# Two-layer modulated transformer: order of the modulation blocks, products and constants in the first attention

### Which function is being tuned?

```python
x = L0_attn_x
mod = (_silu(L0_c) @ L0_wmod).reshape(L0_c.shape[0], 6, 1, -1)
sa, ca, ga, sb, cb, gb = (mod[:, 0], mod[:, 1], mod[:, 2], mod[:, 3], mod[:, 4], mod[:, 5])
ga = (2 * (ga >= 0) - 1) * jnp.maximum(jnp.abs(ga), 0.25)
gb = (2 * (gb >= 0) - 1) * jnp.maximum(jnp.abs(gb), 0.25)
h = _layernorm(x, axis=-1) * (1 + ca) + sa
x = x + ga * _L0_attn_ref(h, L0_attn_Wq, ...)
h = _layernorm(x, axis=-1) * (1 + cb) + sb
x = x + gb * _L0_ffn_ref(h, L0_ffn_gate_weight, ...)
...
```

### What was edited?

The synchronous queue issues blocks 2, 3 and 4 ahead of the residual rows, and block 5 behind them. TensorE makes products 2 and 3 together behind turn -2 (before: 2 behind turn -2, 3 behind turn -1), and products 4 and 5 inside turn 1, after the scores of tile 1 (before: behind turn 0). VectorE takes products 2 and 3 behind turn -1 as before, scales the output weights behind turn 0 (before: -1), takes products 4 and 5 behind turn 1 (before: 0), and prepares the similarity behind turn 3 and the constants behind turn 5 (before: both behind turn 0).

```diff
@@ sync
                 sp.dma_start(xa[:, 0:1], x[:, 0:1]).then_inc(xa_first, 16)
                 sp.dma_start(xa[:, 1:NB], x[:, 1:NB]).then_inc(xa_in, 16)
-                mod_load(2)
+                for j in range(2, 5):
+                    mod_load(j)
                 sp.dma_start(x_res[:], x).then_inc(x_in, 16)
-                for j in range(WMB, 6):
-                    mod_load(j)
+                mod_load(5)
@@ tensor, in turn(), after the scores of s
+                    if s == 1:
+                        mod_row(4)
+                        mod_row(5)
@@ tensor
                 def behind(m):
-                    for j in {-2: (2,), -1: (3,), 0: (4, 5)}.get(m, ()):
-                        mod_row(j)
+                    if m == -2:
+                        mod_row(2)
+                        mod_row(3)
@@ vector, in behind(m)
                     elif m == -1:
                         mod_ready(2)
                         mod_ready(3)
+                    elif m == 0:
                         weights_ready()
-                    elif m == 0:
+                    elif m == 1:
                         mod_ready(4)
                         mod_ready(5)
+                    elif m == 3:
                         similarity_ready()
+                    elif m == 5:
                         constants_ready()
```

### Where does the old version spend its time?

How to read it: one execution, slowest core, us unless ns; L and a number is a source line. 1 busy time by engine, 2 the same in 40 slices (tenths; PEclk the granted TensorE clock), 3 DMA queues, 4 the chain that set the end, 5 groups by cost and what they waited for, 6 DMA issues and landing times. The chain is left out here.

```text
span 2160.6 us, 38662 instructions
## 1 busy us (share of the span) xinstructions
PE 1998.2 (92%) x11188; PEld 1312.1 (61%) x11189; DVE 1002.3 (46%) x3238; ACT 742.0 (34%) x1747; POOL 732.0 (34%) x668
## 2 busy tenths in 40 slices
PE   5899867999999999999999389999889999999998
PEld 3577543555555555555555156666558878788786
DVE  2577668234565322222222266766644543443422
ACT  0233227222222222222222067777643332232222
POOL 1244310455555555545554454545401011011000
PEclk8999879999999999999999689999999999999999
DMA  9123433698888878888887311000011122121220
GB/s 328 43 69 104 156 102 94 153 228 204 192 194 193 196 175 219 222 215 198 206 220 179 82 34 34 25 13 5 30 49 59 61 76 69 59 78 58 78 69 20
DMA packets 107160, 258.55 MB, mean 120 GB/s; under 512 B 25520, under 2 KB 29232, under 8 KB 106928
## 3 DMA queue, kind: packets, MB, share of 16 engines
q1 hardware_dynamic: 64496, 160.69, 23.3%
q0 software_dynamic: 35552, 88.63, 20.4%
q10 hardware_dynamic: 7008, 7.87, 1.0%
HBM read 196.55 MB, written 59.54 MB: 119 GB/s over the span
## 5 line engine op out<-in xcount | busy, mean ns | idle before, releaser
L1262 PE MATMUL bank<-arena 128*128 x1272 | 439.3, 489 | 1.4 <-ACT arena L1303 0.9
L1215 POOL DMA_INDIRECT x_sum<-route,arena x158 | 254.4, 1610 | 186.4 <-DVE route L1379 146.8
L1262 PEld LDWEIGHTS bank<-arena 128*128 128x128 f32 x1272 | 229.6, 190 | 131.7 <-issue 5.8
L1279 PE MATMUL bank<-arena 96*128 x632 | 298.8, 595 | 2.6 <-issue 2.4
L1226 POOL DMA_INDIRECT arena<-h_moe,arena x158 | 155.7, 985 | 219.5 <-DVE arena L1373 211.0
L2031 PE MATMUL bank<-x_hi,w_hi 128*128 128x512 f32 x512 | 201.5, 394 | 6.0 <-DVE x_lo L2160 6.0
L1366 DVE SCALAR_TENSOR_TENSOR arena<-arena,bank 128x192 f32<-128x192 f32 x159 | 66.1, 416 | 301.8 <-ACT arena L1298 301.1
L2031 PE MATMUL bank<-x_lo,w_hi 128*128 128x512 f32 x512 | 203.2, 397 | 0.0
L2031 PE MATMUL bank<-x_hi,w_lo 128*128 128x512 f32 x512 | 202.0, 395 | 0.0
L1298 ACT ACTIVATE arena<-bank 128x192 f32<-128x192 f32 x159 | 52.8, 332 | 357.8 <-PE bank L1262 357.8
L1279 PEld LDWEIGHTS bank<-arena 96*128 96x128 f32 x632 | 107.2, 190 | 81.4 <-issue 81.1
(11 more groups left out here) (345 smaller groups left out, 3498.4 us busy)
## 6 DMA issues: line engine op xcount, KB each, us to landing
arena<-in_moe_up SPq DMA_DIRECT2D x64, 768.0 KB, 6.3
ffn_arena<-in_ffn_up SPq DMA_DIRECT2D x61, 512.0 KB, 3.4
arena<-in_moe_down SPq DMA_DIRECT2D x64, 384.0 KB, 7.6
arena<-in_L_wmod SPq DMA_DIRECT2D x12, 1024.0 KB, 8.0
x_sum<-route SPq DMA_DIRECT2D x18, 256.0 KB, 3.3
x_res<-in_L_attn_x SPq DMA_DIRECT2D x1, 4096.0 KB, 30.3
h_moe<-arena SPq DMA_DIRECT2D x16, 256.0 KB, 2.0
x_sum<-x_res SPq DMA_DIRECT2D x16, 256.0 KB, 2.4
```

The lines of the kernel that those rows point to most:

```text
L1215: nc.gpsimd.indirect_dma_start(out=x_sum[b], out_offset=bass.IndirectOffsetOnAxis(ap=st_dst[:, b], axis=0), in_=y[:, b], in_offset=None, c ...
L1262: mm = nc.tensor.matmul(psum[2 + b][:, 0:2 * FI], xgT[:, b, k], up_ring[:, bass.ds((e % RING) * UPW + k * 2 * FI, 2 * FI)], start=(k == 0) ...
L1279: mm = nc.tensor.matmul(psum[6 + b][:], hiddenT[:, b, n], down_ring[:, bass.ds((e % RING) * DOWNW + n * C, C)], start=(n == 0), stop=(n == 1))
```

### What were the times without the change?

| | before |
|---|---|
| median of 3 runs | 2165.75 us |
| the profiled execution | 2162.39 us |
| its span in the trace | 2160.6 us |
| TensorE busy | 1998.2 us, 92% of the span |
| VectorE busy | 1002.3 us, 46% |
| ScalarE busy | 742.0 us, 34% |
| GpSimd busy | 732.0 us, 34% |
| TensorE busy in 0 to 50 us, granted clock | 27.86 us, 0.83 |
| in 50 to 100 us | 39.80 us, 0.90 |
| in 100 to 150 us | 45.51 us, 1.00 |

### Faster or slower?

Run time stayed within half a per cent, down by 0.45%.

The changed kernel took 2154.58 us (median of 6 runs, 2150.72 to 2160.11), the kernel before 2165.57 us (6 runs, 2163.91 to 2172.4): a ratio of 0.9955, 95% interval 0.9938 to 0.9972, so 0.3 to 0.6% faster (the two medians alone make 0.9949). The profiled execution of after took 2150.72 us, its fastest; its span is 2148.9 us, 11.7 less than before.

What follows compares the result with a forecast made beforehand. Until 75.7 us a chain of transfers, TensorE products and VectorE steps was taken to bound the kernel, then a nearly always busy TensorE. 14.5 + 1.5 - 2 = 14 us off 2165.75 gave 2152 us, range 2146 to 2160.

Steps and rivals of the forecast that it cites:

- Product 3 was to follow product 2 without a wait: Before the first attention: blocks 3 and 4 queued ahead end product 3's 7.42 us wait; both done by 39.9, not 50.2: 10.3 us.
- The residual rows were to land some 10 us later: Load queue: the 4 MB of residual rows land some 10 us later, long before TensorE's first output product at 80.7.
- TensorE's wait of 7.36 us after tile 1's scores: Turn 1: products 4 and 5 fill this wait; first value product at 61.2 us in place of 75.71, 14.5 us.
- The clock, low in before from 73.8 us on: Around the first value product: the clock, low from 73.8 us on, may stay high, 1.5 us more won.
- The similarity and the constants at the end of turns 3 and 5: Steps of 1.2 and 1.1 us between VectorE's copy and TensorE's transposes: 2 us lost.
- the sum: Whole kernel: 14.5 + 1.5 - 2 = 14 us off 2165.75, so 2152 us.
- The rival: Block 5 lands late, TensorE and clock drop before products 4 and 5, constants stall later turns: 2168 us; slower had 0.04.

### Why was the prediction right, and where its terms were not?

(A turn is one step of the pipeline; the first value product is TensorE's first product of probabilities and values, whose bank the modulation products use before it.)

The main cause of the outcome is the order of the loads. With everything else of the change (products 4 and 5 in turn 1, VectorE's scaling of the output weights, similarity and constants behind later turns) and the old order of loads the kernel took 2166.56 us (median of 12) against 2166.53 before (ratio 1.0001): the whole gain is gone. With blocks 3 and 4 of the modulation matrix ahead of the 4 MB of residual rows, and nothing else changed, it took 2155.53 us (median of 5, ratio 0.9939). In the trace of the changed kernel TensorE's 7.42 us wait for block 3 is gone, and product 3 behind it takes 3.5 us at the high clock and not 6.57 at the low one.

- Product 3 was to follow product 2 without a wait, both done 10.3 us earlier, by 39.9 us. Right in its mechanism and about 1 us short: tile 0's scores, the work next in line, start at 38.50, not 50.13, 11.6 us earlier. The surplus is mostly the start of product 2, at 31.47 and not 32.55; but in the six traces with the new order of the loads tile 0's scores began between 38.5 and 40.1 us, so this 1 us is within what executions differ by.
- The residual rows were to land some 10 us later, without harm. They were queued at 19.5 us and not 10.4, but took 25.8 us from there to landing and not 30.3, so they came only 4.6 us later than before; their first use was at 57.4 us, and nothing waited for them.
- TensorE's wait of 7.36 us after tile 1's scores was to be filled with products 4 and 5, and the first value product to come at 61.2 us, once VectorE had spent 4 us on them. Measured 60.41, 15.3 us earlier, forecast 14.5. Two errors cancel, by luck. VectorE came to the two products at 54.6, not 57.2: turn 0 began 1.4 us earlier than forecast, and with the output weights scaled behind it TensorE's work in it took 7.8 us, not 8.4. But VectorE needed 5.7 us, not 4. Two of its steps for block 5 ran beside GpSimd, in the timeline of after:

```profile
56.13 1.34 POOL L438 TENSOR_TENSOR arena<-arena,mod 128x512 f32<-128x512 f32 x1
56.27 1.48 DVE L229 TENSOR_SCALAR arena<-mod 128x512 f32<-128x512 f32 x1
57.43 1.27 POOL L430 TENSOR_TENSOR x_res<-x_res,arena 128x512 f32<-128x512 f32 x1
57.79 1.46 DVE L231 TENSOR_TENSOR arena<-arena,mod 128x512 f32<-128x512 f32 x1
```

  In before the same two steps, with GpSimd idle, took 0.42 and 0.69 us; 1.8 us more stand here straight on the path. (The step ahead of them, L228, took 0.43 us alone in before, at 66.37, and 1.47 beside a GpSimd step, at 36.97.) The Trainium skill (SBUF — State Buffer, section "Who interferes with whom") says that a VectorE instruction with two inputs in SBUF contends with a GpSimd instruction that reads SBUF, as one in a two-port mode does, which a copy or tensor_scalar can enter, and that whoever issues first has the shared ports for its whole instruction while the other fully blocks. The trace agrees: GpSimd started first both times, by 0.14 and 0.36 us, and the two VectorE steps end 0.28 and 0.55 us behind the ends of the GpSimd steps, somewhat less than the 0.42 and 0.69 us that they take alone.
- The clock, low in before from 73.8 us on, was to stay high in that place, for 1.5 us more. This step missed: it gave nothing. Behind the new wait of 4.64 us ahead of the first value product the clock was low (0.56 and 0.59 of full speed from 58 to 66 us) as behind the old one. The value product takes 1.93 us in both, tile 2's scores 1.29 us in both, and from tile 2 to tile 3 after takes 14.45 us, before 14.48.
- The similarity and the constants at the end of turns 3 and 5 were to cost 2 us. Named rightly and sized at less than half: turns 4 and 6 are 2.3 us longer each, 4.6 in all. The 2 us hold for TensorE's direct waits, 1.00 and 1.15, just what the two pieces of VectorE's work take (the forecast's 1.2 and 1.1 had them the wrong way round). Left out were 2.4 us more in all, for the low clock (0.50 of full speed, about 3 us) behind each wait, in which the output product took 4.84 and 4.37 us and not 3.70. With both steps moved into VectorE's idle time of turns 2 and 4, both turns were back at 15.1 us.
- What the sum had no term for: the falls of the clock in other turns. Turn 7 became 3.0 us longer (13.42 for 10.42) and turn 14 1.5, turns 11 and 13 became 3.1 shorter together, and the stretch behind tile 15's scores 2.3 shorter. In the profiled executions: -15.3 + 4.6 + 3.0 + 1.5 - 3.1 - 2.3 makes -11.6, and the next block indeed begins 11.46 us earlier. That the last four come to only 0.9 us together is luck and no merit of the forecast.
- The rival, that block 5 behind the residual rows lands late, TensorE drops before products 4 and 5 and the time is 2168 us, did not come about: the two products ran in one row of 7.15 us at 47.75 without a wait. Its other half, that the moved similarity and constants stall later turns, did.
- The forecast of 2152 us with a range of 2146 to 2160 holds the measured 2154.58. The forecast 14 us are 11.0 by the medians: the 0.8 us more in the head are outweighed by the clock, 1.5 us that did not come and 2.6 more that went in turns 4 and 6. Faster by over 0.5% had a chance of 0.78: the ratio of 0.9955 lies just short of that, and its interval (0.9938 to 0.9972) on both sides.

So, by the medians, a smaller edit does as much as the whole. What the rest of the change wins until the first value product (4.5 us, in the kernel with the old order of the loads) goes again, 3.3 us of it in turns 4 and 6. But the medians of five and six executions, spread over 16 and 9 us, can't tell a few us apart, and the traces say otherwise: with the order of the loads alone the next block began at 294.25 and 298.05 us, with the whole change at 289.76 and 289.58, and these two executions with the order alone took 2165.72 and 2163.20 us, though four others took 2149.74 to 2155.69. Shown is that without the new order nothing is won; whether the rest adds a few us on top of it is open.

That TensorE's stops are what made turns 4 and 6 long is shown, since both are 15.1 us without them; that they cost the kernel time as a whole is not: with the stops removed the kernel took 2156.04 us, no less than the changed kernel, and its trace has the clock falling in turns 7, 9, 11 and 13, which takes 1.7 us in each. Three of these four falls came back in a second execution. Why the clock falls in just those turns, whose waits are much the same as those of undisturbed ones, is open.

### What carries over to other kernels?

Where the first part of a program is fed at the full rate of the DMA engines, look at the order in a queue before anything else: 4 MB that are first used at 79 us stood ahead of 1 MB that TensorE waited for at 36. When small work is moved out of one engine's way, look at what follows it there, and count with a stop of TensorE of 1 us the slow stretch behind it; work put into its engine's idle time cured the two turns here, though the clock took the gain back in others. And a change of three parts should be timed part by part: here the rest was worth nothing without the new order of the loads, and the order alone, by its median, as much as the whole.

### What did the runs show of the hardware?

- A wait of 1.00 us of TensorE (with one of 0.41 us that ended 0.9 us ahead of it), amid a stretch at clock 1.00, was followed by about 3 us at 0.50. In other turns waits of 0.41, 0.46 and 0.68 us with work between them were followed by a fall too, in some turns and not in others of equal make.
- A VectorE step on 512 float32 columns that takes 0.42 us alone took 1.48 us beside a GpSimd operation, and one of 0.69 us took 1.46.
- Which turns are slow is in part a matter of the program's order: two executions of the changed kernel have the same lengths of turns to 0.12 us from turn 4 on, with turn 7 at 13.42 and 13.38 us. In part it is not: with the order of the loads alone turns 5 and 7 took 10.41 and 10.42 us in one execution, 11.84 and 12.04 in the other.
- Where one fall goes, others can come: without the stops of turns 4 and 6 the kernel was 4.95 us ahead of the changed one at tile 8's scores and level again at tile 14's.
